# Transposing gathered embeddings as two 64-row matmuls in two steps, with other constants for TensorE's order and the shares of the sums

## The edit

A group's transpositions become two steps. `transpose` does rows 0-63 of every tile of the group, on rows 0-63 of the array; `lows`, a step of its own that TensorE may put later and that waits for the end of the first, does rows 64-127 on rows 64-127. Each half loads a 64x128 operand and moves a 64x64 identity; both write 64 columns each of the same bank `side`. In the rehearsal both count as form "rows", a half is costed 92, a change of form costs 280 (200 to "cols") in place of 200 (120), and transpositions are taken early when the form is "rows" instead of "full". ScalarE's sums run in pieces of up to 8 pairs instead of 4, its shares rise in all but the first pass, GpSimd's fall with a larger backlog allowed, and GpSimd halves twice at any backlog below the limit.

```diff
-SCALAR_PAIRS = 4
+SCALAR_PAIRS = 8
-LATE_STAGE = 10
+LATE_STAGE = 2
+TOPS = 92
 QUOTA = ({"scalar": 0.86, "gpsimd": 0.00, "vector": 0.14},
-         {"scalar": 0.72, "gpsimd": 0.28, "vector": 0.00},
-         {"scalar": 0.70, "gpsimd": 0.30, "vector": 0.00},
-         {"scalar": 0.70, "gpsimd": 0.30, "vector": 0.00})
-BACKLOG = {"scalar": 22937, "gpsimd": 6112, "vector": 9662}
-HALVE_TWICE = 0.4
+         {"scalar": 0.74, "gpsimd": 0.26, "vector": 0.00},
+         {"scalar": 0.78, "gpsimd": 0.22, "vector": 0.00},
+         {"scalar": 0.74, "gpsimd": 0.26, "vector": 0.00})
+BACKLOG = {"scalar": 22937, "gpsimd": 9779, "vector": 9662}
+HALVE_TWICE = 1.0
...
-            if s < len(self.groups) and have(("transpose", s)):
+            if s < len(self.groups) and have(("lows", s)):
...
-            extra = 0 if mode[0] == shape else 120 if shape == "cols" else 200
+            extra = 0 if mode[0] == shape else 200 if shape == "cols" else 280
...
-                return run("full", ("transpose", s), 107 * (k1 - k0) * self.tiles_of(p), 200)
-            if can_transpose and (early <= 1 or mode[0] == "full"):
+                return run("rows", ("transpose", s), TOPS * (k1 - k0) * self.tiles_of(p), 200)
+            low = todo["lows"]
+            if low < s and have(("transpose", low)):
+                p, k0, k1 = self.groups[low]
+                return run("rows", ("lows", low), TOPS * (k1 - k0) * self.tiles_of(p), 200)
+            if can_transpose and (early <= 1 or mode[0] == "rows"):
                 return transpose()
...
-                    mode[0] = {"unit": "rows", "sum": "cols"}.get(kind, "full")
+                    mode[0] = {"unit": "rows", "transpose": "rows", "lows": "rows", "sum": "cols"}.get(kind, "full")
...
                             at = ((k - k0) * tiles + t) * P
-                            last = pe.matmul(acc(kind, n)[:, 0, at:at + P],
-                                             gathered_into(p, k, PASSES[p][0] + t), ident[:, :],
-                                             start=(at == 0), stop=(at == (k1 - k0) * tiles * P - P), is_transpose=True)
+                            last = pe.matmul(acc(kind, n)[:, 0, at:at + D], gathered_into(p, k, PASSES[p][0] + t)[0:D, :],
+                                             ident[0:D, 0:D], start=True, stop=True, is_transpose=True)
+                    last.then_inc(x_begun, 1)
+                elif kind == "lows":
+
+                    p, k0, k1 = plan.groups[n]
+                    tiles = plan.tiles_of(p)
+                    pe.wait_ge(x_begun, n + 1)
+                    for k in range(k0, k1):
+                        for t in range(tiles):
+                            at = ((k - k0) * tiles + t) * P + D
+                            last = pe.matmul(acc("transpose", n)[:, 0, at:at + D],
+                                             gathered_into(p, k, PASSES[p][0] + t)[D:P, :], ident[D:P, D:P],
+                                             start=True, stop=True, is_transpose=True)
                     last.then_inc(x_transposed, 1)
```

More of the change, by code:

```diff
@@ L338, in rehearse @@
         work = {"scalar": 0.0, "gpsimd": 0.0}
-        todo = {k: 0 for k in ("load", "x_copy", "transpose", "unit", "product", "mlp", "evac")}
+        todo = {k: 0 for k in ("load", "x_copy", "transpose", "lows", "unit", "product", "mlp", "evac")}
         gathers = [(p, f, t) for p in range(len(PASSES)) for f in range(F) for t in range(*PASSES[p])]
@@ L409, in gather_ok @@
             j = self.staged_after[self.staged.index(s)]
-            return j is None or have(("transpose", self.group_of[self.staged[j]]))
+            return j is None or have(("lows", self.group_of[self.staged[j]]))
         def gpsimd():
@@ L693, in build @@
         w_loaded = [sem(f"w_loaded{s}") for s in range(W_LOADS)]
+        x_begun = sem("x_begun")
         x_transposed = sem("x_transposed")
```

## The computation

```python
e = jnp.stack([tbl_f[ids[:, f]] for f in range(40)], axis=1)   # 1024 x 40 x 64
viW = jnp.einsum('bpd,pde->bpe', e[:, i_idx, :], W)            # W: 780 x 64 x 64
z = jnp.einsum('bpe,bpe->bp', viW, e[:, j_idx, :])             # 1024 x 780
h = jnp.concatenate([z, dense_ctx], axis=1)                    # 796 wide
h = jnp.maximum(h @ W_top1 + b_top1, 0.0)                      # 512
h = jnp.maximum(h @ W_top2 + b_top2, 0.0)                      # 256
y = h @ W_top3
```

## Where the time went without the edit

| | before |
|---|---|
| median of 3 runs (lowest to highest) | 613.85 us (613.12 to 614.45) |
| profiled execution's own time | 612.48 us |
| span of that execution | 610.6 us |
| TensorE matmul busy | 583.9 us (96%) |
| ScalarE busy | 552.2 us (90%) |
| VectorE busy | 503.5 us (82%) |
| GpSimd busy | 417.8 us (68%) |
| mean granted TensorE clock | 0.992 |
| L1033, the transpositions | 160 matmuls of 128x128 |
| longest wait of TensorE | 15.7 us in 5 times, L1033 for the gathered rows |

### Its profile

How to read it: one execution, slowest core, us unless ns; L and a number is a source line. 1 busy time by engine, 2 the same in 40 slices (tenths; PEclk the granted TensorE clock), 3 DMA queues, 4 the chain that set the end, 5 groups by cost and what they waited for, 6 DMA issues and landing times.

```text
span 610.6 us, 13745 instructions
## 1 busy us (share of the span) xinstructions
PE 583.9 (96%) x3732; PEld 288.5 (47%) x3732; DVE 503.5 (82%) x502; ACT 552.2 (90%) x4355; POOL 417.8 (68%) x438
## 2 busy tenths in 40 slices
PE   0789999999999999999999999998999999999998
PEld 0335555556555655556336544443443433333346
DVE  0368989999999899989884699988899999998941
ACT  1079999999999999999989999998999999999943
POOL 6777777777778778887788789888787862125000
PEclk9789999999999999999999999999999999999999
DMA  3342443438452434531522102225122302200000
GB/s 71 98 137 71 133 148 111 158 107 279 120 181 72 135 114 131 178 118 24 188 64 63 27 15 64 64 76 172 43 85 86 97 19 79 86 2 0 3 0 1
DMA packets 22719, 55.24 MB, mean 90 GB/s; under 512 B 7761, under 2 KB 9169, under 8 KB 20722
## 3 DMA queue, kind: packets, MB, share of 16 engines
q1 hardware_dynamic: 12402, 43.86, 20.7%
q0 software_dynamic: 10240, 10.51, 8.6%
HBM read 54.33 MB, written 0.00 MB: 89 GB/s over the span
## 4 chain that ended last, share of the span: by engine, by line
PE 88%; POOL 6%; issue 2%; DMA 2%; ACT 2%; DVE 1%; DVEq 0%; ACTq 0%
PE uacc L1051 28%; PE uacc L1061 26%; PE zacc L1074 16%; PE side L1099 6%; PE side L1033 4%; PE uacc L1055 3%; POOL emb L856 2%; POOL prod L867 2%; POOL staged L856 2%; PE side L1104 1%; PE uacc L1099 1%; PE uacc L1104 1%; ACT prod L887 1%; DVE prod L956 1%; DMA staged<-in_tbl,idx 1%
## 5 line engine op out<-in xcount | busy, mean ns | idle before, releaser
L887 ACT ACTIVATE prod<-prod 128x64 f32<-128x64 f32 x2128 | 508.6, 248 | 2.6 <-DVE prod L956 2.6
L887 ACT ACTIVATION_READ_ACCUMULATOR prod<-prod 128x1 f32 x2128 | 414.5, 195 | 0.0
L956 DVE TENSOR_TENSOR prod<-uacc,xt 128x1024 f32<-128x1024 f32 (+1 forms) x216 | 238.4, 1118 | 46.3 <-PE uacc L1061 42.9
L956 DVE TENSOR_TENSOR prod<-uacc,emb 128x1024 f32<-128x1024 f32 x204 | 244.9, 1216 | 27.8 <-PE uacc L1051 26.1
L1051 PE MATMUL uacc<-w_sb,xt 64*128 64x512 f32 x816 | 210.5, 608 | 2.4 <-ACT xt L878 2.1
L1061 PE MATMUL uacc<-xt,w_sb 64*128 64x256 f32 (+1 forms) x1112 | 188.5, 452 | 1.9 <-ACT xt L878 1.7
L856 POOL DMA_INDIRECT emb<-in_tbl,idx x160 | 151.3, 946 | 48.8 <-issue 44.6
L856 POOL DMA_INDIRECT staged<-in_tbl,idx x160 | 151.4, 946 | 44.1 <-issue 41.3
L867 POOL TENSOR_TENSOR prod<-prod 128x512 f32<-128x512 f32 (+1 forms) x114 | 114.8, 1009 | 50.9 <-DVE prod L956 45.6
L1061 PEld LDWEIGHTS uacc<-xt,w_sb 64*128 64x128 f32 x1112 | 102.2, 189 | 78.6 <-issue 47.4
L1074 PE MATMUL zacc<-prod,pick 128*32 128x256 f32 (+1 forms) x1232 | 110.9, 447 | 1.3 <-DVE prod L956 1.3
(11 more groups left out here) (33 smaller groups left out, 96.3 us busy)
## 6 DMA issues: line engine op xcount, KB each, us to landing
w_sb<-in_weights SPq DMA_DIRECT2D x6, 1152.0 KB, 5.3
w_sb<-in_weights SPq DMA_DIRECT2D x6, 1024.0 KB, 4.8
w_sb<-in_weights SPq DMA_DIRECT2D x6, 896.0 KB, 5.0
w_sb<-in_weights SPq DMA_DIRECT2D x6, 768.0 KB, 4.0
w_sb<-in_weights SPq DMA_DIRECT2D x6, 640.0 KB, 3.8
w_sb<-in_weights SPq DMA_DIRECT2D x3, 1280.0 KB, 5.6
w_sb<-in_w SPq DMA_DIRECT2D x2, 1792.0 KB, 9.8
w_sb<-in_weights SPq DMA_DIRECT2D x6, 512.0 KB, 5.9
```

Of the source, the lines that this page charges most:

```text
L887: last = act.activation(pv[:, j * D:(j + 1) * D], pv[:, j * D:(j + 1) * D], ACT.Copy, accum_out=zv[:, j:j + 1])
L956: dve.tensor_tensor(v, u_in, e, ALU.mult).then_inc(prod_ready, 1)
```

## Forecast, written ahead of the run

TensorE was taken to bound the kernel: groups at 35.1 us became 26.6, 8.5 gross; less 2, about 2 and 1 us given back, net 3.5 off 613.9. Forecast 610.3 us, range 605.5 to 615.0.

## Measured

The kernel now needs 1.8% more time.

| | before | after |
|---|---|---|
| median (lowest to highest) | 613.49 us (613.08 to 614.45) | 625.64 us (623.93 to 625.76) |
| ratio, 95% interval | | 1.0183 (1.0166 to 1.0200) |
| span of the profiled execution | 610.6 us | 623.7 us |
| TensorE / ScalarE / VectorE / GpSimd busy | 583.9 / 552.2 / 503.5 / 417.8 us | 586.5 / 561.7 / 500.8 / 415.0 us |
| pair sums of ScalarE | 2128 | 2176 |

The changed kernel is 12.2 us slower, a third fewer changes of form notwithstanding. First TensorE's timeline after, in pass 3, which answers to the earlier trace rows; the columns are the same. L1039 is the first step of a group, L1050 the second.

The account below looks back on a forecast made before the run.

Parts of the forecast that it names:

- TensorE bounds the kernel: In the middle stretch, where the change acts, TensorE is busy 164.77 of 165.00 us, with ScalarE close behind at 161.25.
- The price of a group before, 0.79 and 0.57 us: On TensorE, four whole transpositions cost 0.79 us and two 0.57, both ends included; thirty and twenty groups make 35.1 us.
- the gross gain of 8.5 us: On TensorE, 320 half transpositions at 83 ns, 26.6 us, replace 35.1 us of groups; most changes of form around them go.
- The give-back of 5 us: On TensorE: 2 us for groups beside sums or MLP steps, about 2 for step waits and idle row halves, 1 at start.
- That need not cost, but it caps the gain: ScalarE gets more sums and up to eight pairs ahead of a copy, with under 4 us of room in 165.
- The rival of the prediction: ScalarE saturates and TensorE waits for copies and slots: about 3% more scalar work, 8 us exposed, 617 us; slower: 0.18.
- That a change of form costs: On TensorE, entering a group of whole transpositions between 64-row steps costs about 0.1 us and leaving about 0.1 us.

## Review

### Why the prediction was wrong

The prediction was 610.3 us, 605.5 to 615.0, with 0.64 for faster; the kernel takes 625.6 us.

**The main cause.** The rehearsal inside the kernel, which fixes every engine's order and deals out the sums, made a slower order and deal from the new costs, and most of the loss comes from the raised weights of a change of form (280 and 200 for 200 and 120), which are no cost of the chip. With these weights put back alone the changed kernel takes 618.15 us instead of 625.64; with these weights raised alone the kernel before takes 629.54 us instead of 614.57. Step by step, 614.57 us becomes 618.85 with the two-step form and its cost in the rehearsal, 618.15 with the new shares and pieces, and 625.64 with the raised weights. The rehearsal's own end time moved the same way, from 612.8 to 627.2 us, and with the old weights it is 620.2. What the new order does is seen on GpSimd, which hardly waits during the first 420 us: ahead of the 301st of the 420 products it now has 293 gathers instead of 279 and 66 halvings instead of 70, 13 us more work, and that product starts 15.8 us later. In the chain of work that ended last, followed back from the last instruction, GpSimd's share rose from 6% to 58%, and TensorE's fell from 88% to 24%. VectorE, in its own fixed order, waits 15.8 us for halved sums instead of 8.2, and 4.7 us for ScalarE's slots instead of 1.2. With GpSimd's second halvings cut to one pair the changed kernel takes 617.32 us, with two of 16 sums of each ScalarE unit left out as well 613.59 us, 12 us less. The same cuts bring the kernel before only 2.3 us.

**TensorE bounds the kernel: right for before, and it did not stay so.** Cutting work of both ScalarE and GpSimd left the kernel before at 612.28 us of 614.61, and TensorE has 88% of the chain that ended last in the kernel before. But neither of the two had room: GpSimd, at a busy share of 68%, had no wait for another engine up to 420 us, which the prediction did not look at.

**The price of a group before, 0.79 and 0.57 us, and the gross gain of 8.5 us: the mechanism right, the size too small.** A half transposition was put at 83 ns; in the trace they start about 60 ns apart (four of them between 449.31 and 449.49 us), and the other row half meanwhile takes up the next unit. Read up to the next change of form, where the last unit ahead of a sum pays about 0.17 us more, a group of four adds 0.53 us (0.79 before) and a group of two 0.29 us (0.57 before). That makes about 68 ns a half and an estimated gross gain of 13 us, which TensorE's busy time as a whole does not bear out (586.5 us after, 583.9 before; 580.2 and 584.4 with the second halvings and two of 16 sums cut in both).

**The give-back of 5 us was the wrong kind of term.** The prediction took 5 us off for changes of form that stay, for the wait between the two steps and for a later start, all in TensorE's own steps. What was given back was the whole gain: with the two-step form alone the kernel takes 618.85 us, 4.3 us more than before. With the second halvings and two of 16 sums of each ScalarE unit cut in both kernels, the changed one is still 1.3 us behind, and its TensorE idles 11.1 us between 25 and 360 us, 5.4 of them for gathered rows, where the other idles 4.2.

**"That need not cost, but it caps the gain": the step that failed.** The prediction took the constants as a change of shares, with ScalarE as the only engine at risk. Its sum has no term for the raised weights and the new order of the other engines; that term, put at nothing without a reason, measured 7.5 us in the changed kernel and 15.0 us in the kernel before. The new shares proper are worth little: at the old weights, 618.15 us with them and 618.85 without. The rival of the prediction, ScalarE saturating at 617 us, names an engine that takes part but is not enough: with 48 of its sums left out, the three units that it had been given extra, the changed kernel still takes 625.73 us, and VectorE then waits 24.4 us for GpSimd.

**That a change of form costs: right.** The four whole transpositions of a group took 0.59 us, and about 0.1 us more at either end. The Trainium skill, TensorEngine Tiling (Array Packing), section "Key Properties", says that a change of the tiling mode drains TensorE, and that different tiles can run their loads and matmuls in parallel. The trace agrees with both: about 0.1 us at entering and at leaving a whole transposition, and a unit's matmul on one row half that starts at 449.44 us, ahead of the last half transposition of the group at 449.49.

**What stays open.** How the 4.3 us of the two-step form divide between the form itself and its cost of 92 in the rehearsal, which is above the 68 ns measured, was not taken apart; the late 301st product (431.7 us) and VectorE's 17.6 us of waits for GpSimd point at the order there too. A half priced at 61 and a change of form at 100 and 60 in the rehearsal gave back 9.6 of the 12 us, and still left the kernel at 616.07 us, where the rehearsal itself ends at 608.3; why the chip takes 7.8 us more than it there is not shown. Gathers were never made fewer or moved by themselves, so that they are the part of GpSimd's order that counts is read from the chain and not shown by a run. Whether an order exists in which the cheaper form shows as a gain was not tried further.

### What to carry to other kernels

Where a model inside the kernel fixes the order, a changed cost constant in it changes the schedule of every engine: compare the model's own end time before and after (612.8 and 627.2 us here, against 613.5 and 625.6 on the chip; it lay within 4.1 us of the chip in five of the six orders and 7.8 us too low in the sixth). And look for the engines that would have to take the new order without slack, by waits and not by busy shares, since issue time between gathers does not count as busy. When two engines hold a third up by turns, taking work from one of them may show nothing; relieve both, and do the same to the kernel before, ahead of acquitting either. A cheaper step on the busiest engine was worth nothing here, as the orders of the others did not let its work start earlier.

### What the runs showed of the hardware

- Transpositions of 64 rows follow each other at about 60 ns on one row half, against about 110 ns for whole ones, and product matmuls on the other row half start among them. About 0.17 us of a group's cost shows only later: the last product unit ahead of a sum takes 1.13 us in place of 0.96.
- Cutting GpSimd's 56 second halvings from 16 pairs to one took 28 us off its busy time (112.2 to 83.8 us): one on 16 pairs takes 0.73 us, one on a single pair 0.22 us, for a sixteenth of the elements.
- Gathers that follow each other leave GpSimd every 1.25 us, 0.95 us of it busy and 0.30 us between issues; the 320 of the kernel before take 303 us busy and 86 us between issues, which the page counts as idle.
